# Attention scores from two fp32r parts on two row halves of TensorE, a maximum's product issued beside a score's, in a fused attention and temporal block

### Which function is being tuned?

```python
query = seq2 + b_self
key = jnp.concatenate([seq1 + b_prev, seq2 + b_self], 1)
value = jnp.concatenate([seq1, seq2], 1)
q = (query @ Wq + bq).reshape(b, l2, H, DH).transpose(0, 2, 1, 3)
k = (key @ Wk + bk).reshape(b, l1 + l2, H, DH).transpose(0, 2, 1, 3)
v = (value @ Wv + bv).reshape(b, l1 + l2, H, DH).transpose(0, 2, 1, 3)
score_prev = jnp.einsum('bhqd,bhkd->bhqk', q, k[:, :, :l1]) * SCALE
score_self = (q * k[:, :, l1:]).sum(-1, keepdims=True) * SCALE
score_prev = jnp.where(mask[:, None, None, :], score_prev, -jnp.inf)
weights = jax.nn.softmax(jnp.concatenate([score_prev, score_self], -1), axis=-1)
attn = jnp.einsum('bhqk,bhkd->bhqd', weights[..., :-1], v[:, :, :l1]) + weights[..., -1:] * v[:, :, l1:]
x = x + attn.transpose(0, 2, 1, 3).reshape(b, l2, H * DH) @ Wo + bo
```

### What does the change do?

q and k are cut into two fp32r parts in place of three bf16 ones, and three pairs of parts are stacked, on 48 rows. Even heads stand on partitions 0 to 63, odd heads on 64 to 127, with the mask rows and the tops' rows of their own half. The residual is written straight to the second part; the copies and the third parts are gone. A maximum's product is issued in turn with the score's of a head of the other parity, and two maxima's products so before the first score. The first 14 maxima rotate over four banks. The tops are transposed whole in f32; ScalarE copies them, rounded to fp32r, and VectorE forms the rows that go to the stack from the copy and the bank. The columns of the weights of q and k are ordered to suit. Also changed: the mask source has three rows, set by GpSimd for each b.

```diff
-PARTS = ((0, 0), (0, 1), (1, 0), (1, 1), (0, 2), (2, 0))
+HALF = P // 2
+PARTS = ((0, 0), (0, 1), (1, 0))
 MASK_ROW = DH * len(PARTS)
 TOP_ROW = MASK_ROW + 1
-NPARTS = 3
+NPARTS = 2
+QUADS = H // NB // 2
+TOPS = 2 * NPARTS * QUADS
+TOP_COLS = 72
...
+        four = m_bank + s_bank
+        uses += [(f"m{n % H}", n // H, four[n % 4] if n in FOUR else m_bank[n % 2], (max_ready, n // H, n % H + 1))
+                 for n in range(B * H)]
...
+        def half_of(h):
+            return HALF * (h % 2)
+
+        def place(h):
+
+            return h % 8 // 2, h // 8
+
+        def score_col(h):
+
+            return H // NB * (h // 8) + QUADS * (h % 2) + h % 8 // 2
...
             for n in parts:
-                wait(eng, ready[n], b, 1 if n else NB)
+                wait(eng, ready[n], b, NB)
                 for at, pairs in enumerate(PARTS):
                     if pairs[side] == n:
-                        eng.dma_start(stack[b][at:MASK_ROW:len(PARTS), :, :], part[b][n]).then_inc(done[b], 16)
+                        for half in (0, HALF):
+                            eng.dma_start(stack[b][half + at:half + MASK_ROW:len(PARTS), :, :, :].bitcast(F32),
+                                          part[b][n][half:half + HALF].bitcast(F32)).then_inc(done[b], 16)
...
         def top_rows_into_stack(eng, b, e):
 
-            dst = q_stack[b][TOP_ROW:TOP_ROW + NPARTS, :, :].rearrange("r (h e) t -> r h e t", e=NB)[:, :, e, :]
-            eng.dma_start(dst, top_t[b][:, e, :]).then_inc(max_stacked[e][b], 16)
+            for half in range(2):
+                at = HALF * half + TOP_ROW
+                eng.dma_start(q_stack[b][at:at + NPARTS, :, e, :].bitcast(F32),
+                              top_t[b][TOPS // 2 * half:TOPS // 2 * half + TOPS // 2, e, :].bitcast(F32)).then_inc(max_stacked[e][b], 16)
...
             def max_scores(b, h):
 
                 if h == 0:
-                    pe.wait_ge(q_stacked[b], 16 * len(PARTS))
-
-                    pe.wait_ge(k_stacked[b], 16 * (len(PARTS) if b else len(PARTS) - NPARTS))
-                    pe.wait_ge(k_high_stacked, 16 * NPARTS)
-                    pe.wait_ge(mask_stacked[b], 16)
-                    pe.wait_ge(stack_consts[b], 32)
+                    pe.wait_ge(q_stacked[b], 32 * len(PARTS))
+                    if b:
+                        pe.wait_ge(k_stacked[b], 32 * len(PARTS))
+                    else:
+                        pe.wait_ge(k_stacked[b], 32)
+                        pe.wait_ge(k_high_stacked, 64)
+                    pe.wait_ge(mask_stacked[b], 32)
+                    pe.wait_ge(ones_stacked[b], 32)
                 dst = bank(f"m{h}", b)
-                rows = slice(0, MASK_ROW + 1)
-                for t in range(NB):
-                    last = mm(dst[:, T * t:T * t + T], q_stack[b][rows, slot(h), blk(t)], k_stack[b][rows, slot(h), :],
+                rows = slice(half_of(h), half_of(h) + MASK_ROW + 1)
+                q, e = place(h)
+
+                def one(t):
+                    return mm(dst[:, T * t:T * t + T], q_stack[b][rows, q, e, blk(t)], k_stack[b][rows, q, e, :],
                               start=True, stop=True)
-                last.then_inc(pe_max.sem, 1)
+                return one, pe_max.sem
 
             def top_rows(b, e):
 
-                wait(pe, top_chain, b, 6 * e + 6)
+                wait(pe, top_chain, b, 4 * e + 2)
                 dst = bank(f"top{e}", b)
                 for t in range(NB):
-                    last = tr(dst[0:TOP_PADS * H // 2, P // 2 * t:P // 2 * t + P // 2].bitcast(BF16),
-                              top_part[b][:, t, e, :, :].rearrange("p r h -> p (r h)"), ident_b[:, :])
+                    last = tr(dst[0:TOP_COLS, blk(t)], top[b][:, e, t, :], ident[:, :])
                 last.then_inc(pe_top.sem, 1)
 
             def scores(b, h):
 
                 if h % 8 == 0:
-                    pe.wait_ge(max_stacked[h // 8][b], 16)
+                    pe.wait_ge(max_stacked[h // 8][b], 32)
                 dst = bank(f"a{h}", b)
-                rows = slice(0, TOP_ROW + NPARTS)
-                for k in range(NB):
-                    last = mm(dst[:, T * k:T * k + T], k_stack[b][rows, slot(h), blk(k)], q_stack[b][rows, slot(h), :],
+                rows = slice(half_of(h), half_of(h) + TOP_ROW + NPARTS)
+                q, e = place(h)
+
+                def one(k):
+                    return mm(dst[:, T * k:T * k + T], k_stack[b][rows, q, e, blk(k)], q_stack[b][rows, q, e, :],
                               start=True, stop=True)
-                last.then_inc(pe_score.sem, 1)
+                return one, pe_score.sem
+
+            def side_by_side(*products):
+
+                for n in range(NB):
+                    for one, done in products:
+                        last = one(n)
+                        if n == NB - 1:
+                            last.then_inc(done, 1)
...
+            for n in range(0, LAG - 1, 2):
+                side_by_side(max_scores(0, n), max_scores(0, n + 1))
+                if n == 10:
+                    top_rows(0, 0)
+                for m in (n, n + 1):
+                    product_of, b, ns, ks = after_max[m]
+                    product_of(b, ns, ks)
+                if n == 6:
+                    self_of(1)
+            side_by_side(max_scores(0, LAG - 1))
+            for m in (LAG - 1, LAG):
+                product_of, b, ns, ks = after_max[m]
+                product_of(b, ns, ks)
+            for s in range(B * H):
+                n = s + LAG
+                if s == 4:
+                    top_rows(0, 1)
                 if n < B * H:
-                    max_scores(n // H, n % H)
-                    if n == 10:
-                        top_rows(0, 0)
-                    if n == 0:
-                        pe.wait_ge(wv_copied, 1)
-                        pe.wait_ge(wv_rested, 1)
-                    if n in after_max:
-                        product_of, b, ns, ks = after_max[n]
-                        product_of(b, ns, ks)
-                    if n == 7:
-                        self_of(1)
-                if n >= LAG:
-                    if s >= 5 and s % 4 == 1:
-                        values((s // 4 - 1) // 4, (s // 4 - 1) % 4)
-                    for stage in after_score.get(s, ()):
-                        stage()
+                    side_by_side(max_scores(n // H, n % H), scores(s // H, s % H))
+                else:
+                    side_by_side(scores(s // H, s % H))
+                if s >= 5 and s % 4 == 1:
+                    values((s // 4 - 1) // 4, (s // 4 - 1) % 4)
+                for stage in after_score.get(s, ()):
+                    stage()
...
             def top_copy(b, e):
                 wait(act, pe_top, b, e + 1)
-                fn(top_t[b][:, e, :], bank_of[f"top{e}", b][0:NPARTS * H // 2, 0:P].bitcast(BF16), ACT.Copy)\
-                    .then_inc(top_t_ready.sem, 1)
-                if (b, e) == (0, 0):
-                    wait(act, top_t_ready, b, e + 1)
-                    top_rows_into_stack(act, b, e)
...
-            def middle(b, name, bias, part, res, high, res_made, mid, es=range(NB)):
-
-                if b:
-                    wait(dve, mid, b - 1, 1)
+            def residual(b, name, bias, part, high, made, es=range(NB)):
+
                 for e in es:
                     wait(dve, high, b, e + 1 if b == 0 else NB)
-                    v.scalar_tensor_tensor(res[:, e, :], block_of(name, b, e), bias[:, e:e + 1], part[b][0][:, e, :],
-                                           ALU.add, ALU.subtract).then_inc(res_made.sem, 1)
-
-            def lower(b, part, res, mid, low):
-
-                wait(dve, mid, b, 1)
-                v.tensor_tensor(part[b][2], res[ALL], part[b][1], ALU.subtract).then_inc(low.sem, 1)
-
-            def middle_q(b, es=range(NB)):
-                middle(b, "q", bias_q, q_part, q_res, q_high, q_res_made, q_mid, es)
-
-            def lower_q(b):
-                lower(b, q_part, q_res, q_mid, q_low)
-
-            def middle_k(b, es=range(NB)):
-                middle(b, "k", bias_kp, k_part, k_res, k_high, k_res_made, k_mid, es)
-
-            def lower_k(b):
-                lower(b, k_part, k_res, k_mid, k_low)
+                    v.scalar_tensor_tensor(part[b][1][:, e, :], block_of(name, b, e), bias[:, e:e + 1],
+                                           part[b][0][:, e, :].bitcast(F32), ALU.add, ALU.subtract).then_inc(made.sem, 1)
...
+            def tops(b, e):
 
                 hs = slice(H // 2 * e, H // 2 * e + H // 2)
-                n = 6 * e
-                if stage == 0:
-                    wait(dve, max_ready, b, H // 2 * e + H // 2)
-                    wait(dve, self_score_ready, b, 1)
-                    v.tensor_tensor(top[b][:, :, hs], row_max[b][:, :, hs], self_score[b][:, :, hs], ALU.max)\
+                n = 4 * e
+                wait(dve, max_ready, b, H // 2 * e + H // 2)
```

(141 more changed lines are left out.)

61 lines of the change are left out of this document (22 added, 39 removed).

### What did one profiled run look like?

One profiled execution on the slowest core, in us unless ns is written; L12 is line 12 of the kernel. 1 busy time (PEld: TensorE's weight loads), 2 busy tenths in 40 slices (PEclk: granted clock), 3 DMA queues, 4 the chain that ended last, 5 costly groups with the idle time before them and its releaser, 6 DMA issues.

```text
span 107.6 us, 1931 instructions; the slowest of 8 cores (106.1 to 107.6 us)
## 1 busy us (share of the span) xinstructions
PE 94.9 (88%) x667; PEld 72.4 (67%) x667; DVE 77.8 (72%) x184; ACT 51.9 (48%) x108; POOL 46.4 (43%) x69
## 2 busy tenths in 40 slices
PE   4968499999999799998999999999999999999900
PEld 1315498898878454553656659978888978898700
DVE  2474869689999969965495991838993386827991
ACT  4955484994124867977766629381031302031200
POOL 5878715449700030002399900072658728440220
PEclk9999859999999999999999999999999999999995
DMA  0897488997770830000000000000000000000022
GB/s 12 173 247 245 126 174 249 261 187 229 212 208 29 289 112 3 0 5 0 11 0 0 3 6 0 0 0 0 0 0 0 0 9 0 0 0 0 0 97 97
DMA packets 7188, 8.03 MB, mean 75 GB/s; under 512 B 1554, under 2 KB 5413, under 8 KB 7179
## 3 DMA queue, kind: packets, MB, share of 16 engines
q1 hardware_dynamic: 6800, 7.45, 25.5%
q0 software_dynamic: 352, 0.45, 1.4%
q10 hardware_dynamic: 27, 0.01, 0.0%
HBM read 4.11 MB, written 0.52 MB: 43 GB/s over the span
## 4 chain that ended last, share of the span: by engine, by line
PE 48%; DVE 23%; issue 9%; DMA 7%; POOL 6%; SPq 2%; ACT 1%; POOLq 1%; DVEq 0%
DVE row_max L1016 12%; DMA xt<-in_xt 7%; PE o_bank L516 6%; PE s_bank L399 5%; PE o_bank L399 4%; POOL qk_room L1399 4%; PE m_bank L483 4%; PE x_bank L390 3%; PE m_bank L567 3%; PE o_bank L390 3%; PE s_bank L503 3%; DVE qf L1075 2%; PE o_bank L539 2%; PE x_bank L539 2%; PE s_bank L610 2%
## 5 line engine op out<-in xcount | busy, mean ns | idle before, releaser
L1016 DVE TENSOR_REDUCE row_max<-m_bank 128x2 f32<-128x512 f32 x32 | 20.1, 683 | 2.3 <-PE m_bank L483 2.2
L798 ACT ACTIVATE probs<-s_bank 128x512 f32<-128x512 f32 x25 | 14.4, 596 | 6.3 <-PE s_bank L503 6.1
L483 PE MATMUL m_bank<-k_stack,q_stack 97*128 97x256 bf16 x64 | 12.4, 276 | 1.0 <-DVE row_max L1016 0.5
L503 PE MATMUL s_bank<-q_stack,k_stack 100*128 100x256 bf16 x50 | 9.0, 274 | 0.4 <-DMA q_stack<-top_t 0.2
L1399 POOL TENSOR_TENSOR qk_room<-qk_room 128x448 f32<-128x448 f32 (+2 forms) x6 | 5.4, 904 | 7.4 <-DVE qk_room L1118 7.2
L516 PE MATMUL o_bank<-probs,v_ones 128*32 128x256 f32 x128 | 8.6, 385 | 0.0
L428 PE MATMUL o_bank<-warm 128*128 128x512 bf16 x17 | 6.2, 533 | 2.4 <-DVE warm L1182 1.4
L1390 POOL TENSOR_TENSOR state_in<-far_in,mod_n 128x512 f32<-128x512 f32 (+1 forms) x4 | 4.1, 1056 | 9.0 <-DVE mod_n L1089 9.0
L483 PEld LDWEIGHTS m_bank<-k_stack,q_stack 97*128 97x128 bf16 x64 | 4.5, 99 | 4.0 <-DVE row_max L1016 3.0
L1399 POOL TENSOR_TENSOR qk_room<-qk_room,v_self 128x384 f32<-128x384 f32 (+3 forms) x8 | 5.8, 721 | 2.3 <-DVE v_self L1118 1.4
L1380 POOL TENSOR_TENSOR self_pv<-v_self,self_p 128x512 f32<-128x512 f32 x2 | 2.5, 1240 | 9.7 <-issue 9.7
(11 more groups left out here) (286 smaller groups left out, 279.4 us busy)
## 6 DMA issues: line engine op xcount, KB each, us to landing
q_stack<-qk_room SPq DMA_DIRECT2D x12, 128.0 KB, 3.2
k_stack<-qk_room SPq DMA_DIRECT2D x9, 128.0 KB, 2.4
x2t<-in_x2t SPq DMA_DIRECT2D x2, 258.0 KB, 6.5
xt<-in_xt SPq DMA_DIRECT2D x2, 258.0 KB, 8.2
wg<-in_wg SPq DMA_DIRECT2D x1, 512.0 KB
out<-result SPq DMA_DIRECT2D x4, 128.0 KB, 1.8
k_stack<-qk_room POOLq DMA_DIRECT2D x3, 128.0 KB, 2.7
soma_room<-in_wq SPq DMA_DIRECT2D x1, 256.0 KB, 4.3
```

What stands on the lines that cost most here:

```text
L483: last = mm(dst[:, T * t:T * t + T], q_stack[b][rows, slot(h), blk(t)], k_stack[b][rows, slot(h), :], start=True, stop=True)
L503: last = mm(dst[:, T * k:T * k + T], k_stack[b][rows, slot(h), blk(k)], q_stack[b][rows, slot(h), :], start=True, stop=True)
L798: fn(probs[:, h % 8, :, :], halves(bank_of[f"a{h}", b]), ACT.Exp, scale=SCALE).then_inc(probs_ready.sem, 1)
L1016: v.reduce_max(row_max[b][:, :, h], halves(bank_of[f"m{h}", b]), AX.X).then_inc(max_ready.sem, 1)
```

### How fast was the old version?

| | before |
|---|---|
| time, median of 3 runs (lowest to highest) | 108.39 us (108.3 to 108.52) |
| profiled execution: time / span of its slowest core | 109.44 us / 107.6 us |
| TensorE products (PE) busy | 94.9 us, 88% |
| VectorE (DVE) busy | 77.8 us, 72% |
| ScalarE (ACT) busy | 51.9 us, 48% |
| GpSimd (POOL) busy | 46.4 us, 43% |
| chain that ended last | PE 48%, DVE 23%, issue 9%, DMA 7% |

### What was expected?

VectorE was taken as the cap: 23.6 + 32 x 0.613 + 0.5 + about 2.4 = 46.1 us against 48.5, the last tops saving 0.5 to 1 more. Some 3 us less 0.8 gave 106.2 us, between 104.3 and 108.1.

### Did it help?

The edit cost 22.8% of the run time.

The kernel took 133.62 us (median of 4 runs, 132.68 to 136.04) against 108.35 us before; the ratio is 1.228, with a 95% interval of 1.221 to 1.235. Medians and ranges here are of all executions; ratios leave out those in which the cores of one die ran longer at a lower clock than the other's, which was so in one of 18 of the kernel before (118.6 us) and in all six of the run with a product in each step. The cores no longer agree: spans run from 119.4 to 130.8 us, where before they lay within 106.1 to 107.6 us, and by and large a core is the longer the lower its granted clock was.

A forecast was written before the change was run, and what follows sets the result against it.

The forecast's parts named there:

- overlap of half-row products that frees TensorE: From the first maximum's product to the scores' end: products on opposite row halves overlap, saving 5.3 us of TensorE in all.
- VectorE's maxima as the cap: From first maximum to scores' end: VectorE's 32 reductions at 0.613 us limit the gain, ending at 46.1 us against 48.5.
- The step of the prediction that failed: Maxima and scores: product times read from the profile before, such as 0.12 us per fp32r product of 256 columns, carried over.
- the steps before the first maximum lie off the path: Before the first maximum: the three-part residual steps don't set the time, since the chain there is TensorE's; no size given.
- The prediction's start of the maxima: Start of VectorE's maxima: 23.6 us, the first term of VectorE's least time of 46.1 us.
- 0.22 us saved for each pair: Maxima and scores on TensorE: 17 maximum-score pairs and 7 pairs of maxima each save this by overlapping, 5.3 us in all.
- The way to a slower kernel that the prediction named as the strongest: Maxima and scores: row halves don't overlap in fp32r, both engines wait 0.5 to 1 us at four tops; slower: chance 0.12.
- The tops' longer way through ScalarE and VectorE: Tops: ScalarE's copy, a VectorE step amid the maxima, then the DMA; for this 0.8 us came off some 3 us saved.

### Why was the prediction wrong?

It forecast 106.2 us, in a range of 104.3 to 108.1, by overlap of half-row products that frees TensorE, with VectorE's maxima as the cap. The kernel took 133.6 us, against 108.4 us before.

**The main cause is TensorE's clock, which products on 49 and 51 rows lose on most cores.** With the rows of these products cut from 97 and 100 to 49 and 51, and nothing else changed but the exponent's scale, the kernel before took 131.3 us in place of 108.4, seven of its eight cores fell to the granted clock of 0.50, though TensorE never waited longer than 0.5 us there, and spent about 25 to 48 us at it. The step of the prediction that failed is that every duration in its sum was read from rows at full clock and carried over: it put the loss of the clock at nothing and gave no reason. Of the change it counted that products of half the depth leave room for a second one, but not that the clock might not hold with them. How much is the number of rows and how much that they fit into one row half, the runs don't fully part: over 65 and 68 rows, just past a half and otherwise the same, two of eight cores fell and the kernel took 117.8 us.

**How much is the clock.** In the profiled execution after, a core at 0.816 took 130.8 us and one at 0.922 took 119.4 us. At half rate they spent about 2 x 0.184 x 130.8 = 48 us and 2 x 0.078 x 119.4 = 19 us, so a microsecond at half rate cost about 11.4 / 29 = 0.39 us. The kernel before with 49 and 51 rows gives the same price: 110.3 us on the core that kept the clock, 128.5 us on one that spent 48 us at half rate, 18.2 / 48 = 0.38 us. Carried on to the 2 us that a core spent so before, this gives an estimate of 113 us for the kernel after: some 18 us of the 25 are the clock, and by this estimate the change would have been slower without its loss too, since the spans of before are 106 us.

**The wait before the first maximum was not foreseen.** The prediction said that the steps before the first maximum lie off the path, as TensorE's own chain set it. On core 0 the stacks now landed at 24.8 us, TensorE waited 4.3 us (4.0 to 4.7 us on the eight cores), and the first product started at 25.1 us in place of 21.6. That is 3.5 us directly, and 3.1 us of it were there when the last of these DMAs was issued, at 20.15 us in place of 17.08. It throws the clock down earlier, too: with the wait filled by products of a constant tile the kernel took 126.7 us, 6.9 us less. It isn't the main cause. With the wait filled all eight cores still lost the clock once each step issued a maximum's product beside a score's. And a wait of 3.7 us at the same place of the kernel before made it 114.5 us, and the clock was low for 3.4 to 6.8 us only, with full-depth products behind the wait. The prediction's start of the maxima, 23.6 us, was also that of the slowest core alone: there the first product started at 23.15 us, on the seven others at 21.4 to 21.8 us.

**The overlap came, and was paid for at each change of rows.** That an fp32r pair on opposite halves runs side by side was right: the two products start within 0.01 us of each other. The prediction's sum counted 0.22 us saved for each pair. Not in it was that a change between products on a row half and on 128 rows costs about 0.13 us (0.86 us in place of 0.59 for a maximum's product on 49 rows and three value products, at full clock, with two changes). The Trainium skill, TensorEngine Tiling (Array Packing), Key Properties, says that a change of tiling mode drains the engine; this case's numbers agree, and with 65 rows, which no longer fit a half, the cost was gone (0.60 us). In the first steps, where a pair of maxima alternates with value products, two maxima's and six value products took 1.34 us at full clock, more than the 1.18 us one behind the other.

**Issuing the two products in turn ties them together.** Where a maximum's product has to wait until VectorE frees its bank, the score's product beside it waits as well. On the core of 119.4 us TensorE waited 3.9 us for such banks, in six waits; before, 0.5 us in one. The prediction's sum has no term for it.

**The way to a slower kernel that the prediction named as the strongest had the wrong cause and a twentieth of the size.** It was no overlap between the row halves and waits at the tops (the rows of maxima that go back into the stack), 109.5 us. The tops' longer way through ScalarE and VectorE is visible, but small: TensorE's weight loads and products waited 0.8 and 0.5 us for those rows' DMA on the core of 119.4 us, against 0.9 and 0.2 us before.

How the remaining 3 us or so beyond the clock and the late start divide between the changes of rows, the joint steps in which a score waits for a maximum's bank as well, and the tops' way wasn't tried by itself and stays open. So does what held SyncE's queue, in which two of the k DMAs took 3.71 us to issue, where one took 0.61 us before.

### What carries over to other kernels?

Packing two short products side by side saves TensorE's time only while the array keeps its clock: look at the granted clock of the stretch, at the rows each product uses, and at how full the engine would be once they overlap. A half-depth product between full-depth ones pays at both ends, here about 0.13 us each time, so put half-depth products in long runs, if at all. Products issued in turn also wait in turn: one whose bank isn't free holds up the other. A time taken from rows at full clock is a conditional one; write beside it what keeps the clock, and what a wait ahead of it does.

### What did the runs show that was not expected?

TensorE's record can be full, 5.00 of 5.00 us, while the granted clock stays at 0.50 for tens of microseconds. The Trainium skill, TensorE: Matmul & The Clock Gate, Part 1, says that activity releases the throttle; here TensorE was as busy as before in the stretch in which the clock fell (on core 0 5.00 of 5.00 us from 25 to 30 us with 49 and 51 rows, against 4.76 us with 97 and 100 rows, where it stayed at 1.00), and the rows of the products made the difference.

The loss is a matter of each core and each execution. With the score products of the kernel before on 65 and 68 rows six cores had spans of 106.0 to 106.4 us, and two fell (111.6 us at a clock of 0.938 and 115.5 us at 0.895); in three further executions the core that took 116 us was a different one each time. A kernel whose time is that of the slowest of eight cores pays for the one that falls.

More full-depth work in each step doesn't buy the clock back for nothing. With the wait filled and a product of 0.217 us on 128 rows ahead of each score product, three cores kept a clock of 0.99 and still took 123.3 us or more, where a core at 0.938 took 117.8 us without these products; in a step at full clock 0.28 us go on two changes of rows.
